# Mixing the tokens' transposes with products, and zero-padding 64-partition operands to 128, in a two-layer transformer kernel

### What does this kernel compute?

```python
# tokens
patches = x.reshape(b, C, h, P, w, P)
patches = patches.transpose(0, 2, 4, 3, 5, 1).reshape(b, h * w, P * P * C)
z = _layernorm(patches, ln1_g, ln1_b)
z = jnp.einsum('bnp,pe->bne', z, W_proj) + b_proj
z = _layernorm(z, ln2_g, ln2_b)
...
# the MLP's last product (H = 256, I = 704)
h = _act_fake_quant(jax.nn.silu(gate) * up, clip_down[0])
return jnp.einsum('bsi,hi->bsh', h, _weight_fake_quant(w_down))
```

### Which lines change?

On TensorE each piece `turn(w + 1, c)` now comes after every second product of pass `w`; the copies on ScalarE and VectorE are put in the order that goes with this, and `variance` and `rstd2_rows` move in between the products of the next pass. The lower patch tile and the lower diagonal tile get 128 partitions, whose upper half GpSimd zeroes once, so every transpose is 128 by 128; the turned tokens stand at a spacing of 256 in their bank, and the copies skip the padding. In the MLP the sixth block of `w_down` is zeroed in its upper 64 partitions, and all six products read 128 partitions.

```diff
-        xw = [sb("tok_patch_hi", [128, SIDE, ROWS * PIX]), sb("tok_patch_lo", [64, SIDE, ROWS * PIX])]
+        xw = [sb("tok_patch_hi", [128, SIDE, ROWS * PIX]), sb("tok_patch_lo", [128, SIDE, ROWS * PIX])]
...
-        dg = [sb(f"tok_rstd_diag{g}", [size[g], SIDE, size[g]]) for g in range(2)]
+        dg = [sb(f"tok_rstd_diag{g}", [128, SIDE, size[g]]) for g in range(2)]
...
+        def turned(n):
+            return bk[n % 3].rearrange("p (v t) -> p v t", v=2)[:, :, 0:TW // 2]
...
# ScalarE
+            xt_copy(1, 0)
+            xt_copy(1, 2)
             for w in range(3):
                 act.wait_ge(s_rp, w + 1)
                 act.activation(rb[:, w, :], bk[rows_bank[w]][:, 0:TW], ACT.Copy).then_inc(s_rb, 1)
             act.wait_ge(s_cz, 1)
-            for w in range(1, 3):
-                xt_copy(w, 0)
-                squared(w - 1, 0)
-                xt_copy(w, 2)
-                squared(w - 1, 1)
-                xt_copy(w, 4)
+            xt_copy(1, 4)
+            squared(0, 0)
+            xt_copy(2, 0)
+            squared(0, 1)
+            xt_copy(2, 2)
+            squared(1, 0)
+            xt_copy(2, 4)
+            squared(1, 1)
...
# GpSimd
+            pool.wait_ge(s_zero, 1)
+            pool.memset(xw[1][64:128, :, :], 0.0).then_inc(s_pad, 1)
+            pool.memset(dg[1][64:128, :, :], 0.0).then_inc(s_pad, 1)
+            pool.wait_ge(s_pad, 2)
...
# VectorE
+            xt_copy(1, 1)
             scaled(0, 0)
+            xt_copy(1, 3)
+            xt_copy(1, 5)
             scaled(0, 1)
-            for w in range(1, 3):
-                for c in (1, 3, 5):
-                    xt_copy(w, c)
-                variance(w - 1)
-                normal(w - 1)
-                scaled(w, 0)
-                scaled(w, 1)
+            xt_copy(2, 1)
+            variance(0)
+            scaled(1, 0)
+            xt_copy(2, 3)
+            normal(0)
+            xt_copy(2, 5)
+            scaled(1, 1)
+            variance(1)
+            scaled(2, 0)
+            normal(1)
+            scaled(2, 1)
...
# TensorE
-                            o = 192 * v + 128 * g
-                            i = pe.transpose(bk[n % 3][:, o:o + size[g]], xw[g][:, 2 * w + v, 128 * c:128 * c + 128],
-                                             k.ident[0:size[g], 0:size[g]])
+                        o = 256 * v + 128 * g
+                        i = pe.transpose(bk[n % 3][:, o:o + 128], xw[g][:, 2 * w + v, 128 * c:128 * c + 128], k.ident[:])
...
-            turn(0)
-            project(0, 0)
+            for c in range(6):
+                turn(0, c)
             for w in range(3):
-                rstd_rows(w)
-            project(0, 1)
-            for w in range(1, 3):
-                turn(w)
-                variance(w - 1)
-                project(w, 0)
-                rstd2_rows(w - 1)
-                project(w, 1)
+                for e in range(2):
+                    for c in range(6):
+                        project(w, e, c)
+                        if w >= 1 and e == 0 and c == 3:
+                            variance(w - 1)
+                        if w >= 1 and e == 1 and c == 1:
+                            rstd2_rows(w - 1)
+                        if w < 2 and c % 2 == 1:
+                            turn(w + 1, 3 * e + c // 2)
+                    if w == 0 and e == 0:
+                        for v in range(3):
+                            rstd_rows(v)
...
# MLP
+        pool.memset(self.k.wdT[:, MI - 1, :], 0.0).then_inc(self.s_z, 1)
...
-                                         hb[q][0:PART[m], m, j, 0:NT], wdT[0:PART[m], m, :],
+                                         hb[q][:, m, j, 0:NT], wdT[:, m, :],
```

More of the change, by code:

```diff
@@ L101, in tokens @@
         one = sb("tok_ones", [128, 128])
-        dg = [sb(f"tok_rstd_diag{g}", [size[g], SIDE, size[g]]) for g in range(2)]
-        s_dg = sem("s_tok_rstd_diag")
+        dg = [sb(f"tok_rstd_diag{g}", [128, SIDE, size[g]]) for g in range(2)]
+        s_dg, s_pad = sem("s_tok_rstd_diag"), sem("s_tok_pads")
         st = [sb(f"tok_st{g}", [size[g], SIDE, 2, 6]) for g in range(2)]
@@ L190, in xt_copy @@
                     act.wait_ge(s_y, 2 * (w - 1))
-                act.activation(xt[w % 2][:, c, :], bk[n % 3][:, 0:TW], ACT.Copy).then_inc(s_te[0], 1)
+                act.activation(xt[w % 2][:, c, :].rearrange("p (v t) -> p v t", v=2), turned(n), ACT.Copy).then_inc(s_te[0], 1)
             def squared(w, e):
@@ L201, in patch @@
                     act.wait_ge(s_img[g], 64 if g == 0 else 32)
-                act.activation(xw[g][:, w, :].rearrange("p (r x) -> p r x", x=PIX), img[g][:, :, PIX * w:PIX * w + PIX],
+                act.activation(xw[g][0:size[g], w, :].rearrange("p (r x) -> p r x", x=PIX), img[g][:, :, PIX * w:PIX * w + PIX],
                                ACT.Copy).then_inc(s_xw[g], 1)
@@ L291, in _ @@
                 for w in range(SIDE):
-                    i = dve.tensor_scalar(dg[g][:, w, :], k.ident[0:size[g], 0:size[g]], rs[g][:, w:w + 1], None, ALU.mult)
+                    i = dve.tensor_scalar(dg[g][0:size[g], w, :], k.ident[0:size[g], 0:size[g]], rs[g][:, w:w + 1], None, ALU.mult)
                 i.then_inc(s_dg, 1)
@@ L301, in xt_copy @@
                     dve.wait_ge(s_y, 2 * (w - 1))
-                dve.tensor_copy(xt[w % 2][:, c, :], bk[n % 3][:, 0:TW]).then_inc(s_te[1], 1)
+                dve.tensor_copy(xt[w % 2][:, c, :].rearrange("p (v t) -> p v t", v=2), turned(n)).then_inc(s_te[1], 1)
             def scaled(w, e):
@@ L362, in _, with turn, project @@
             pe.matmul(bk[7][:, 0:2], per_pd[:], cc[:], start=True, stop=True).then_inc(s_cm, 1)
[L364 to L372, removed]
-                            o = 192 * v + 128 * g
-                            i = pe.transpose(bk[n % 3][:, o:o + size[g]], xw[g][:, 2 * w + v, 128 * c:128 * c + 128],
-                                             k.ident[0:size[g], 0:size[g]])
-                    i.then_inc(s_tp, 1)
-            def project(w, e):
-                if w == 0 and e == 0:
+            def turn(w, c):
+                n = 6 * w + c
+                if n == 0:
+                    pe.wait_ge(s_pad, 2)
+                if n >= 3:
+                    wait_xt(pe, n - 3)
+                for v in range(2):
+                    for g in range(2):
+                        if c == 0:
+                            pe.wait_ge(s_xw[g], 2 * w + v + 1)
+                        o = 256 * v + 128 * g
+                        i = pe.transpose(bk[n % 3][:, o:o + 128], xw[g][:, 2 * w + v, 128 * c:128 * c + 128], k.ident[:])
+                i.then_inc(s_tp, 1)
+            def project(w, e, c):
+                if w == 0 and e == 0 and c == 0:
                     pe.wait_ge(s_wq, 1)
-                if w >= 1:
+                if w >= 1 and c == 0:
                     pe.wait_ge(s_t, 2 * (w - 1) + e + 1)
[L383 to L388, removed]
+                if e == 0:
+                    wait_xt(pe, 6 * w + c)
+                i = pe.matmul(bk[4 + e][:, 0:TW], wq[:, 3 * (c % 2) + c // 2, half(e)], xt[w % 2][:, c, :],
+                              start=(c == 0), stop=(c == 5))
+                if c == 5:
+                    i.then_inc(s_y, 1)
             def rstd_rows(w):
@@ L396, in rstd_rows @@
                 for g in range(2):
-                    i = pe.matmul(rows[:, :, 128 * g:128 * g + size[g]], one[0:size[g], :], dg[g][:, 2 * w:2 * w + 2, :],
+                    i = pe.matmul(rows[:, :, 128 * g:128 * g + size[g]], one[:], dg[g][:, 2 * w:2 * w + 2, :],
                                   start=True, stop=True)
@@ L1988, in rounded @@
             act.wait_ge(self.s_inv, 1)
-            act.wait_ge(self.s_z, 4)
+            act.wait_ge(self.s_z, 5)
         for j in range(m):
```

### Where does the old version spend its time?

The page is one execution under the profiler, slowest core; times in us unless marked ns, Lnnn a source line. Parts: engine busy times, 40 slices in busy tenths (PEclk is TensorE's granted clock), DMA queues, the critical chain, the costliest instruction groups (busy, mean ns, idle before and its releaser), DMA issues. The chain is left out here.

```text
span 1056.3 us, 21929 instructions
## 1 busy us (share of the span) xinstructions
PE 905.5 (86%) x7928; PEld 762.2 (72%) x7928; DVE 645.2 (61%) x1627; ACT 508.7 (48%) x1146; POOL 366.3 (35%) x371
## 2 busy tenths in 40 slices
PE   2997699999999629999918999999999999984777
PEld 2565577778787627888717999999989899982344
DVE  5425488887978312242125577777777777655876
ACT  2312366666656301105244646565556556437763
POOL 2100344564655438400025535444353533210000
PEclk8768799997978559999956999999999999996989
DMA  8400200000000047745000000000000000000003
GB/s 189 128 16 0 81 2 2 8 10 10 13 13 8 15 115 259 246 153 187 15 22 12 13 6 8 6 5 9 0 9 0 7 0 0 2 1 0 1 7 80
DMA packets 32136, 43.76 MB, mean 41 GB/s; under 512 B 9240, under 2 KB 26210, under 8 KB 32068
## 3 DMA queue, kind: packets, MB, share of 16 engines
q1 hardware_dynamic: 21776, 32.29, 10.5%
q0 software_dynamic: 8880, 10.50, 3.5%
q10 hardware_dynamic: 1412, 0.05, 0.1%
HBM read 34.14 MB, written 9.04 MB: 41 GB/s over the span
## 5 line engine op out<-in xcount | busy, mean ns | idle before, releaser
L1600 ACT ACTIVATE ta_o_hi<-ps 128x276 fp32r<-128x276 f32 x256 | 98.9, 403 | 146.4 <-PE ps L1526 146.4
L1543 PE MATMUL ps<-ta_o_hi,tied_w_hi 128*128 128x276 f32 x512 | 159.6, 312 | 0.0
L1747 DVE TENSOR_TENSOR ta_o_lo<-ps,ta_o_hi 128x276 fp32r<-128x276 f32 x256 | 105.3, 445 | 87.0 <-ACT ta_o_hi L1600 86.2
L1544 PE MATMUL ps<-ta_o_lo,tied_w_hi 128*128 128x276 f32 x512 | 148.6, 290 | 0.0
L1545 PE MATMUL ps<-ta_o_hi,tied_w_lo 128*128 128x276 f32 x512 | 148.4, 290 | 0.0
L1859 POOL TENSOR_TENSOR ta_e<-ta_e,ta_rc 69x552 f32<-69x552 f32 x64 | 70.9, 1107 | 163.3 <-DVE ta_rc L1733 163.2
L1543 PEld LDWEIGHTS ps<-ta_o_hi,tied_w_hi 128*128 128x128 f32 x512 | 97.1, 190 | 5.5 <-issue 3.9
L1069 POOL TENSOR_TENSOR at_e<-at_e,at_rc 69x552 f32<-69x552 f32 x64 | 69.6, 1107 | 80.8 <-DVE at_rc L1005 80.7
L1544 PEld LDWEIGHTS ps<-ta_o_lo,tied_w_hi 128*128 128x128 f32 x512 | 97.2, 190 | 0.0
L1545 PEld LDWEIGHTS ps<-ta_o_hi,tied_w_lo 128*128 128x128 f32 x512 | 97.0, 189 | 0.0
L1524 PE MATMUL ps<-ta_at_hi,ta_xhi 69*128 69x276 f32 x256 | 78.5, 307 | 5.6 <-DVE H L1753 3.8
(11 more groups left out here) (287 smaller groups left out, 2123.9 us busy)
## 6 DMA issues: line engine op xcount, KB each, us to landing
w<-in_L_ffn_W SPq DMA_DIRECT2D x16, 1024.0 KB, 7.8
ex_tied_w<-in_L_attn_weight POOLq DMA_DIRECT2D x4, 1024.0 KB, 10.6
img_hi<-in_x SPq DMA_DIRECT2D x4, 576.0 KB, 10.6
expert_rows<-zero SPq DMA_DIRECT2D x4, 552.0 KB
wide<-expert_rows SPq DMA_DIRECT2D x8, 276.0 KB
expert_outputs<-ex_y SPq DMA_DIRECT2D x8, 276.0 KB
img_lo<-in_x SPq DMA_DIRECT2D x2, 576.0 KB, 17.4
out<-H SPq DMA_DIRECT2D x8, 144.0 KB
```

Source lines behind the costliest of these rows:

```text
L1543: pe.matmul(o, w_hi, o_hi, start=(g == 0 and t == 0), stop=False)
L1544: pe.matmul(o, w_hi, o_lo, start=False, stop=False)
L1600: return act.activation(dst, src, ACT.Copy)
L1747: dve.tensor_tensor(ol[g % 2][:, :, c, o:o + NT], vb[:, j, 0:CW].rearrange("p (h t) -> p h t", h=4), oh[g % 2][:, :, c, o:o + NT], ALU.sub ...
```

### How fast was the old version?

| | us |
|---|---|
| median of 3 runs (lowest, highest) | 1061.48 (1054.57, 1062.7) |
| profiled execution, its own time | 1058.1 |
| its span | 1056.3 |
| TensorE matmul busy, share of the span | 905.5, 86% |
| VectorE busy | 645.2, 61% |
| ScalarE busy | 508.7, 48% |
| GpSimd busy | 366.3, 35% |
| mean granted TensorE clock | 0.899 of full speed |

### What happened to the run time?

Run time went down by 2.8%.

| | before | after |
|---|---|---|
| median, us (lowest, highest) | 1062.09 (1054.57, 1062.8) | 1030.79 (1028.61, 1032.12) |
| profiled execution, us | 1058.1 | 1031.3 |
| its span, us | 1056.3 | 1029.5 |
| TensorE matmul busy, us | 905.5 | 879.0 |
| mean granted TensorE clock | 0.899 | 0.911 |

The ratio is 0.9719, 95% interval 0.9671 to 0.9766. In a later pair of runs the same change gave 0.9773, 0.9737 to 0.9808 (1034.0 against 1057.04 us). The two intervals overlap; the second is the tighter.

What follows compares the result with a forecast made beforehand. TensorE was taken to set the pace from about 27 to 94 us. Gains of 9.6, 2.9, 1.5 and 1 made 15 us, less 5, plus 2.5 in the MLP: 12.5 off 1061 gives 1048.5 us, range 1040 to 1058.

Steps and rivals of the forecast that it cites:

- That each padded transpose costs 0.11 us, and a turning with its variance 4.0 instead of 8.8: Tokens' second and third turnings: with every transpose 128 by 128, each saves 4.8 us, together 9.6 us.
- That the mixture holds the clock behind the turnings: Tokens' products after the turnings: if the mixture holds the clock, they give back 2.9 and an estimated 1.5 us.
- That ScalarE's copies limit the first turning, 1 us: Tokens' first turning, still ahead of all products: ScalarE's copies limit it, so only 1 us is gained.
- That 5 us go to a start at the lower clock and to new waits: Tokens: 5 us taken off the 15 us gain, for the mixture's start at the lower clock and new waits on copies.
- That VectorE's 3.2 us of work per four samples leaves 2.5 us in the MLP: MLP's last product: VectorE's 3.2 us against TensorE's 3.6 leaves 0.3 us in each of eight groups, 2.5 us.

### Why was the prediction wrong?

The forecast was 1048.5 us, 12.5 us less than before, with 1040 to 1058 as its range; the kernel took 1030.79, which is 31.3 us less, and 23.0 us less than the kernel before when both ran again later.

**The main cause is the padding.** With the padding of tokens and MLP and the old order of work the kernel took 1034.03 us, with the mixture as well 1034.0, against 1057.04 before. The tokens' padding alone gave 20.8 us by the medians (1036.09 against 1056.85), the MLP's 4.4 (1052.5), the mixture without padding 5.6, with executions spread from 1046.34 to 1062.02. In the one of these that was traced, 1057.72 us, the tokens' part was 3.7 us shorter.

**Why the padding pays.** A change between instructions of 128 and of 64 partitions costs TensorE time by itself: putting the two high transposes of a piece before the two low ones, with the same instructions, cut four from 0.92 to 0.63 us, 0.145 us for each change left out. In the MLP's product, where the columns stay at 256 and only the height changes, padding took six products from 0.89 to 0.67 us, 0.11 us a change. Padded, a transpose costs 0.11 us though the lower one then has twice the columns. "TensorEngine Tiling (Array Packing)" of the Trainium skill says under Key Properties that changing the tiling mode drains TensorE. The price of each change fits that, but no row here shows a drain or a mode. The second effect is the clock: the unpadded turnings in blocks left the products behind them at a granted clock of 0.50, and the padded ones stayed at 1.00 once it was up, mixed or not. With half the changes, in the kernel with the two loops swapped, the clock fell behind the second turning and stayed at 1.00 behind the third. Why the unpadded blocks lower the clock stays open.

**Step by step**, from the starts of TensorE's rows in the kernel before and in the one with the tokens' padding alone, which keeps the order of work and so can be laid beside it. A turning is the 24 transposes of a pass. The rows of the kernel before between which the stretches lie:

```profile
27.03 0.45 PE L374 MATMUL ps<-ident,tok_patch_hi 128*128 128x128 f32 x1
...
35.41 5.49 PE L386 MATMUL ps<-tok_xt,tok_w_centred 128*128 128x384 f32 x12
...
67.74 0.27 PE L374 MATMUL ps<-ident,tok_patch_hi 128*128 128x128 f32 x1
...
76.27 5.53 PE L386 MATMUL ps<-tok_xt,tok_w_centred 128*128 128x384 f32 x12
...
87.70 1.50 PE L407 MATMUL ps<-tok_one_256th,tok_z_squared 128*128 128x1 f32 x12 [1.37 <-ACT tok_z_squared L197]
...
108.43 0.69 PE L653 MATMUL ps<-ident,at_hn 69*128 69x69 f32 x4 [4.70 <-ACT at_hn L830]
```


| stretch | before, us | padded, us | saved | forecast |
|---|---|---|---|---|
| first turning | 8.38 | 4.91 | 3.47 | 1 |
| products and rows of pass 0 | 12.33 | 10.82 | 1.51 | 0 |
| second turning and variance | 8.76 | 3.99 | 4.77 | 4.8 |
| products of pass 1 | 11.24 | 8.49 | 2.75 | 2.9 |
| third turning and variance | 8.53 | 3.93 | 4.60 | 4.8 |
| products of pass 2, to the variance | 11.43 | 10.02 | 1.41 | 1.5 |
| from there to the attention | 20.73 | 19.59 | 1.14 | 0 |
| taken off for new waits and a late clock | | | | -5 |

They add up to 19.65 us; the padded turning began 0.65 us later, which leaves the 19.0.

- *That each padded transpose costs 0.11 us, and a turning with its variance 4.0 instead of 8.8:* right, to 0.2 us. The price came from six instructions of 128 by 128 that are not transposes but products with the identity; that a transpose costs the same, 0.11 us, was assumed, and the padded rows bear it out.
- *That the mixture holds the clock behind the turnings:* the size was right (2.75 and 1.41 us against 2.9 and 1.5, the first of which its own rows put at 2.83), the cause wrong. The padding holds it; the mixture is not needed.
- *That ScalarE's copies limit the first turning, 1 us:* wrong, 3.47. With the tokens' padding alone ScalarE did start its later copies 1.1 us apart, with a patch copy between two of them, but the four padded transposes of a piece took 0.85 us at the lower clock and never waited; with three banks the copies trailed behind, the last from 34.09 us, when the turning had ended at 32.59.
- *That 5 us go to a start at the lower clock and to new waits:* the failed step that weighs most. The clock came up with the padded first turning: at 32.3 us with the tokens' padding alone, before the first product, and at 33.4 us in the full change, 0.1 us after its first product began at 33.26. The kernel before reached it at about 38 us. The only new wait of note was 0.85 us for VectorE's diagonals with the tokens' padding alone; the full change has none up to the last variance. The forecast subtracted a loss that no row showed. A late clock did show in the mixture without padding, where it was still 0.50 at 45 us.
- *That VectorE's 3.2 us of work per four samples leaves 2.5 us in the MLP:* the limit was right, the size half. Most groups now last 3.08 us, VectorE's cast, scalings and sum back to back; against 3.57 this saves 0.5 us a group rather than 0.3, where the forecast's own 3.6 less 3.2 would have been 0.4. The last group needs no cast on VectorE (2.45 us from sum to sum), and the first, at the lower clock, ends 0.86 us sooner (6.09 instead of 6.95 us after the first product). Seven groups from sum to sum took 20.7 instead of 25.0 us; with 0.17 us more behind the last sum, the stage lost 5.0.

Without the 5 us taken off, and with the measured 3.5 for the first turning and 5.0 for the MLP, the same sum gives 22.5 us, close to the 23.0 of the later pair of runs. Part of that closeness is luck: the sum still leaves out the 1.51 and 1.14 us that the table shows and the forecast put at nothing, and with all rows of the table and the MLP's 5.0 it would be 24.0. The rest of the first pair's 31.3 us is not settled piece by piece. The profiled pair holds 3.0 us between the attention's first transpose and the experts' first product. That stretch varied from 279.4 to 283.2 us in these kernels and was 283.2, as before the change, in a second profile of the full change, so they are not put down to the change. The kernel before itself ran from 1052.6 to 1062.8 us.

### What carries over to other kernels?

Where 64-partition and 128-partition operands alternate on TensorE, count the changes, not only the columns: zeroing the missing half once, in an idle stretch of another engine, was worth 23 us here, and where there is no room for that, grouping equal heights together gave 11.7 us in the tokens by swapping two loops, in one run. Take the price of the uniform stream from another run of uniform instructions in the same trace, and don't discount it for losses that no row shows. Before reordering work to hold the clock, see whether the instructions themselves are what lowers it.

### What had not been expected of the hardware

- TensorE had no idle row from 48 to 54 us in the kernel before, and its clock still fell to 0.50; with the tokens' padding alone a dense block of padded transposes, with no product among them, had the clock up from 0.50 before it ended (27.7 to 32.6 us). In the three other traces with padded tokens it rose at 33.4 to 33.5 us, just after the block's end at 33.3.
- Products do not always raise it sooner. In the mixture of unpadded transposes and products it stayed at 0.50 beyond 45 us, later than with the products in a block (1.00 from 40 us on).
- In the unpadded last product of the MLP the clock's rise varied between executions. It was 0.50 from 1014 to 1029 us with the mixture alone, as the windows below show, while the kernel before had 0.92 in its second 5 us; the 192 products then spread over 35.4 us (first start to last) instead of 30.9. The kernel with the two loops swapped was as late, and the one with the tokens' padding alone as early as the kernel before. All four traces with the block padded had it up within 10 us. These 4.4 us may be a part of the spread between executions of the kernel before; no run shows it.

```profile
1014.00:1019.00 5.00, 4.95 (x20) 2.84 (x21) 1.81 (x4) 4.80 (x5) 0.00 (x0) 0.50 0.02 5
1019.00:1024.00 5.00, 5.00 (x21) 2.89 (x20) 2.87 (x4) 3.34 (x3) 0.00 (x0) 0.50 0.02 7
1024.00:1029.00 5.00, 5.00 (x22) 2.86 (x20) 2.52 (x4) 1.61 (x2) 0.00 (x0) 0.50 0.21 51
```
